# Scaling the expert weights on GpSimd and ScalarE instead of VectorE, in a fused graph and mixture-of-experts kernel

## The chip, the core and the metric

The kernel runs on one core of a Trainium2 chip. The metric is device time in microseconds (us); the kernel before takes 981.35 us, the median of three runs (981.24 to 983.45). TensorE (PE in the views) multiplies matrices, VectorE (DVE), ScalarE (ACT) and GpSimd (POOL) work on tiles of 128 partitions in the memory SBUF, and SyncE (SP) issues transfers; PSUM is the memory that TensorE writes.

## What is computed

`x` is 4096 tokens by 256, `adj` a 4096 x 4096 matrix. There are eight experts, of which each token takes two.

```python
# graph stage
head = (adj > 0) / max(sqrt(sum((adj > 0)**2, -1)), 1e-12)
inc = adj + head
x = x + (inc @ layernorm(x)) / sum(inc, -1)
# expert stage
flat = layernorm(x)
top_vals, top_idx = top_k(softmax(flat @ router_w + router_b), 2)
comb = einsum("tk,tke->te", top_vals / sum(top_vals), onehot(top_idx))
hidden = relu(einsum("td,edf->etf", flat, w1) + b1)
eout = einsum("etf,efd->etd", hidden, w2) + b2
x = x + einsum("te,etd->td", comb, eout)
```

## The kernel before

**Graph stage (up to about 554 us).** A loop runs over 32 tiles of 128 adjacency rows; `t` is the tile, `u = t % 4` its place in a group of four, `i = t // 4` the group. A tile has four column groups `g` of 1024 columns. For each group, ScalarE counts the positive entries (`count`, L835), VectorE adds the head (`incidence`, L1035, inputs `mask` and `adj_tiles`, both in SBUF), TensorE transposes it into PSUM (L1317), ScalarE takes the high part (`split_hi`, L847), VectorE the low part (`split_lo`, L1050, one input in PSUM), and TensorE multiplies both with the normalised tokens (L1332, L1337). The tile's end is worked on while the next tiles run: `part` (GpSimd, L747), residual and statistics (VectorE, L1059, L1065), `normalise` (VectorE, L1082), its high and low parts (ScalarE L870, GpSimd L753), and routing in batches of four tiles by short VectorE steps, such as L1167 and L1169 in `take_second`. GpSimd scatters routed rows by indirect transfers (L764).

**The weights.** Beside this, in each group `i` of four tiles, one expert's two weight matrices are prepared, 128 x 2048 each, in halves `h` of 1024 columns. SP loads `w_in` (L641), ScalarE sums the squares (L893), TensorE and ScalarE make the norm, VectorE turns it into a column `w_scale` (`weight_scale`, L1089 to L1092). Then, in the kernel before:

- VectorE multiplies `w_in` by `w_scale` in place (`scale_weights`, L1098), one half at `g = 3` of an even tile and one at `g = 0` of the next;
- ScalarE rounds the half to fp16, `w_parts[:, 0]` (`high_weights`, L909);
- GpSimd subtracts, which gives the low part `w_parts[:, 1]` (`split_weights`, L740), both halves one after the other, ahead of its next tile's `part`;
- SP stores both parts to `split_weights` in DRAM (`store_weights`, L646), then loads the next `w_in`.

The first matrix (`which = 0`) is scaled at `u = 2` and split by GpSimd while tile `u = 3` runs; the second at the next group's `u = 0`, and split while `u = 1` runs. All engines run their instructions in the order written; semaphores order them against each other. The signals here are `w_scale_ready`, `w_scaled`, `w_hi_ready`, `w_parted`, `w_stored`. `wait_apart` on GpSimd is a wait followed by an increment of another semaphore.

**Expert stage (from about 584 us).** The last routing steps and small tables run on VectorE, SP and ScalarE clear the ends of the expert regions (`clear_end`, from `pad_rows`), SP loads the split weights (L304) and the routed tokens (L323), and TensorE runs 36 tiles of 256 tokens through both products (L455, L470). The sixteenth matrix is scaled and split while this starts.

Of the kernel before, what the change touches and what calls it, by code (L numbers as in the profile page):

```python
# [5 lines left out]
ALU = mybir.AluOpType  # L6
ACT = mybir.ActivationFunctionType
AX_X = mybir.AxisListType.X
F32 = mybir.dt.float32
# [7 lines left out]
P = 128  # L17
# [12 lines left out]
def is_static(v):  # L30
    return isinstance(v, int)


def wait(eng, semaphore, value):


    if is_static(value) and value <= 0:
        return
    eng.wait_ge(semaphore, value)


def gnn_moe_kernel(nc, x, adj, router_w, router_b, w1, b1, w2, b2, out):
    N, D = x.shape
    E, _, F = w1.shape
# [10 lines left out]
    with ctx:  # L55
        def sb(name, shape, dt, stack=ctx):
            return stack.enter_context(nc.sbuf_tensor(name, shape, dt))
# [4 lines left out]
        def sem(name):  # L62
            return ctx.enter_context(nc.semaphore(name))

        W = F * D // P
        WH = W // 2
# [77 lines left out]
        w_both = sb("w_both", [P, 2], F32)  # L144
        w_sum = sb("w_sum", [P, 1], F32)
        w_cut = sb("w_cut", [P, 1], F32)
        w_scale = sb("w_scale", [P, 1], F32)


        stats = sb("stats", [P, 2, XCH, 6], F32)  # L150
# [32 lines left out]
        w_parts = sb("w_parts", [P, 2, W], F16, st2)  # L183
# [3 lines left out]
        with ExitStack() as st1:  # L187
            x_in = sb("x_in", [P, 4, XCH, D], F32, st1)

        w_in = sb("w_in", [P, 2, W], F32, st2)  # L190
# [35 lines left out]
        w_squared, w_total, w_rooted, w_norm_ready, w_cut_ready, w_scale_ready = (  # L226
            sem("w_squared"), sem("w_total"), sem("w_rooted"), sem("w_norm_ready"), sem("w_cut_ready"),
            sem("w_scale_ready"))
# [461 lines left out]
        def wait_apart(pool, semaphore, value):  # L690

            if is_static(value) and value <= 0:
                return
            pool.wait_ge(semaphore, value)
            pool.sem_inc(pool_waited, 1)

        @block.gpsimd
        def _(pool):
# [36 lines left out]
            def split_weights(e, which):  # L735
                n = e * 2 + which
                for h in range(2):
                    cols = slice(h * WH, (h + 1) * WH)
                    wait_apart(pool, w_hi_ready, n * 2 + h + 1)
                    nc.gpsimd.tensor_tensor(w_parts[:, 1, cols], w_in[:, which, cols], w_parts[:, 0, cols], ALU.subtract  # L740
                                            ).then_inc(w_parted, 1)

# [63 lines left out]
        def _(act):  # L806
# [95 lines left out]
            def high_weights(e, which, h):  # L902

                n = e * 2 + which
                act.wait_ge(w_scaled, n * 2 + h + 1)
                if h == 0:
                    wait(act, w_stored, n * 16)
                cols = slice(h * WH, (h + 1) * WH)
                nc.scalar.activation(w_parts[:, 0, cols], w_in[:, which, cols], ACT.Copy).then_inc(w_hi_ready, 1)  # L909

            def weights(u, i, g):

# [79 lines left out]
        def _(dve):  # L992
# [92 lines left out]
            def weight_scale(e, which):  # L1085

                n = e * 2 + which
                dve.wait_ge(w_rooted, n + 1)
                nc.vector.tensor_scalar(w_norm[:, which, bass.ds(e, 1)], w_root[:], TINY, None, ALU.max).then_inc(w_norm_ready, 1)  # L1089
                nc.vector.tensor_scalar(w_cut[:], w_root[:], TINY, 1.0 / W_TOP, ALU.max, ALU.mult).then_inc(w_cut_ready, 1)  # L1090
                dve.wait_ge(w_cut_ready, n + 1)
                nc.vector.reciprocal(w_scale[:], w_cut[:]).then_inc(w_scale_ready, 1)  # L1092

            def scale_weights(e, which, h):

                dve.wait_ge(w_scale_ready, e * 2 + which + 1)
                cols = w_in[:, which, h * WH:(h + 1) * WH]
                nc.vector.tensor_scalar(cols, cols, w_scale[:, 0:1], None, ALU.mult).then_inc(w_scaled, 1)  # L1098

            def router(t, u):  # L1100
                dve.wait_ge(logits_psum, t + 1)
# [111 lines left out]
            def step(t, u, i):  # L1213
                start = is_static(t) and t == 0
                behind = lambda k: not is_static(t) or t >= k
                ahead = lambda k: not is_static(t) or t + k < NT
                for g in range(GROUPS):
                    if start and g <= 1:
                        for c in (2 * g + 4, 2 * g + 5):
                            ln_stats(c)  # L1220
                    split_lo(t, u, g)
                    if start and g <= 1:
                        incidence(t, u, g + 2)
                        for c in (2 * g + 4, 2 * g + 5):
                            ln_norm(c)
                    if start:
                        if g == 2:
                            degree(t, u)
                            head_scale(1, 1)
                        if g == 3:  # L1230
                            head_scale2(1, 1)
                            degree2(t, u)
                            incidence(1, 1, 0)
                            incidence(1, 1, 1)
                        continue
                    if g == 0:
                        if u == 3 or (u == 1 and (not is_static(i) or i >= 1)):
                            scale_weights(i if u == 3 else i - 1, 0 if u == 3 else 1, 1)
                        incidence(t, u, 2)
                        if behind(3):  # L1240
                            if u == 3 and (not is_static(i) or i >= 1):
                                dve.wait_ge(route, (i - 1) * STEPS + 6)
                            router(t - 3, (u + 1) % 4)
                    if g == 1:
                        residual(t - 1, u - 1)
                        incidence(t, u, 3)
                        row_stats(t - 1, u - 1)
                        dve.wait_ge(x2_stats, t)
                        if ahead(1):
                            head_scale(t + 1, u + 1)  # L1250
                        moments(t - 1)
                    if g == 2:
                        if ahead(1):
                            head_scale2(t + 1, u + 1)
                        degree(t, u)
                        if ahead(1):
                            incidence(t + 1, u + 1, 0)
                        degree2(t, u)
                        norm_scale(t - 1)
                        if u == 2:  # L1260
                            weight_scale(i, 0)
                        if u == 0:
                            weight_scale(i - 1, 1)
                    if g == 3:
                        if u % 2 == 0:
                            scale_weights(i if u == 2 else i - 1, 0 if u == 2 else 1, 0)
                        if ahead(1):
                            incidence(t + 1, u + 1, 1)
                        normalise(t - 1, u - 1)
                    batches(u, g, i)  # L1270
# [25 lines left out]
            take_second(two[1], lastf[1], either_last[:, 1, :, :], (b + 1) * STEPS)  # L1296
            find_places(two[1], lastf[1], tr_ps[:, 1, 0:(BT // 2 + 1) * E], slot_last[:, :, two[1]], b + 1)
            dve_tables(dve)
            scale_weights(E - 1, 1, 0)
            scale_weights(E - 1, 1, 1)  # L1300
            dve_experts(dve)

        @block.tensor
# [139 lines left out]
```

## Time and profile before

| | |
|---|---|
| median of three runs | 981.35 us |
| the profiled execution, its own time | 979.81 us |
| its span, first to last instruction | 978.0 us |
| TensorE busy, matmuls | 891.8 us (91%) |
| VectorE busy | 652.4 us (67%) |
| ScalarE busy | 627.6 us (64%) |
| GpSimd busy | 349.5 us (36%) |
| mean granted TensorE clock | 0.974 of full speed |

The span is what the views below divide up; the execution's own time has 1.8 us more around it. Busy shares are means over both stages, and matmuls are pipelined, so a busy TensorE need not be at its peak.

### The profile page before, as it was taken

How to read it: one execution, taken by the hardware profiler on the slowest of the kernel's cores; microseconds unless marked ns; L12 is line 12 of the kernel's file. 1: busy time of each engine (PE TensorE's matmuls, PEld its weight loads, DVE VectorE, ACT ScalarE, POOL GpSimd, SP SyncE). 2: the span in 40 equal slices, each digit the busy share in tenths (PEclk: the TensorE clock that was granted, in tenths of full speed). 3: DMA queues.
4: the chain of work that ended last, by engine and by line, in shares of the span. 5: the costliest groups of instructions: out<-in, count | busy, mean ns of one | idle time of the engine just before them, and what ended most of it. 6: DMA issues, size and time to landing. Idle time of an engine off the chain costs nothing.

```text
span 978.0 us, 22673 instructions
## 1 busy us (share of the span) xinstructions
PE 891.8 (91%) x6796; PEld 793.2 (81%) x6797; DVE 652.4 (67%) x1368; ACT 627.6 (64%) x1120; POOL 349.5 (36%) x262
## 2 busy tenths in 40 slices
PE   0699999999999999999998719999999999999994
PEld 0589988988888888888887608888888888888883
DVE  5768789899998998999987833434434434434432
ACT  5778777877777687768783417566566466466561
POOL 4402133534534445335352641242233232232232
PEclk9999999999999999999999959999999999999997
DMA  6974767577665866686624489953333333333352
GB/s 238 237 297 162 280 223 262 205 272 264 248 228 218 310 222 242 219 296 232 255 108 130 152 279 272 338 131 55 51 50 53 50 50 54 51 48 54 46 78 36
DMA packets 114759, 170.99 MB, mean 175 GB/s; under 512 B 62800, under 2 KB 102288, under 8 KB 106384
## 3 DMA queue, kind: packets, MB, share of 16 engines
q1 hardware_dynamic: 91040, 142.89, 44.5%
q0 software_dynamic: 13440, 18.36, 10.9%
q10 hardware_dynamic: 10224, 9.03, 2.8%
q8 instruction: 32, 0.52, 0.2%
q14 instruction: 23, 0.19, 0.1%
HBM read 114.23 MB, written 45.79 MB: 164 GB/s over the span
## 4 chain that ended last, share of the span: by engine, by line
PE 73%; DVE 9%; ACT 7%; issue 6%; DMA 2%; SPq 1%; ACTq 1%; POOL 0%; DVEq 0%; POOLq 0%
PE h_ps L455 20%; PE y_ps L470 19%; PE acc_ps L1332 17%; PE acc_ps L1337 9%; PE tr_ps L1317 7%; DVE adj_tiles L1035 3%; ACT mask L835 3%; ACT inc_hi L847 3%; DVE inc_lo L1050 2%; PE lg_ps L1361 1%; DMA expert_rows<-pad_rows 1%; DVE second L1167 1%; DVE stats L1003 1%; DVE tok L1082 1%; ACT w_junk L893 0%
## 5 line engine op out<-in xcount | busy, mean ns | idle before, releaser
L1332 PE MATMUL acc_ps<-cur,inc_hi 128*128 128x512 f32 x1024 | 373.2, 401 | 4.8 <-DVE inc_lo L1050 4.8
L1337 PE MATMUL acc_ps<-cur,inc_lo 128*128 128x256 f32 x1024 | 292.6, 291 | 14.8 <-DVE inc_lo L1050 14.8
L506 ACT ACTIVATE rows<-h_ps,b_scaled,relu_scale 128x256 f32<-128x256 f32 x288 | 142.4, 559 | 148.8 <-PE h_ps L455 148.4
L1332 PEld LDWEIGHTS acc_ps<-cur,inc_hi 128*128 128x128 f32 x1024 | 195.4, 191 | 45.2 <-DVE inc_lo L1050 6.6
L455 PE MATMUL h_ps<-x_t,w_resident 128*128 128x256 f16 x1728 | 196.8, 275 | 20.4 <-DMA x_t<-expert_rows 20.4
L1337 PEld LDWEIGHTS acc_ps<-cur,inc_lo 128*128 128x128 f32 x1024 | 196.2, 192 | 18.4 <-DVE inc_lo L1050 17.0
L1035 DVE SCALAR_TENSOR_TENSOR adj_tiles<-mask,rinv,adj_tiles 128x1024 f32<-128x1024 uint8 x128 | 204.8, 1600 | 0.0
L455 PEld LDWEIGHTS h_ps<-x_t,w_resident 128*128 x1728 | 170.2, 98 | 41.3 <-issue 20.5
L470 PE MATMUL y_ps<-w_resident,h_hl 128*128 x1728 | 194.4, 273 | 0.0
L1050 DVE TENSOR_TENSOR inc_lo<-tr_ps,inc_hi 128x1024 fp32r<-128x1024 f32 x128 | 155.8, 1218 | 50.7 <-ACT inc_hi L847 50.2
L544 DVE TENSOR_TENSOR h_hl<-rows,h_hl 128x1024 f16<-128x1024 f32 x72 | 88.2, 1225 | 149.0 <-ACT h_hl L513 143.8
L470 PEld LDWEIGHTS y_ps<-w_resident,h_hl 128*128 128x128 f16 x1728 | 169.0, 98 | 19.6
L847 ACT ACTIVATE inc_hi<-tr_ps 128x1024 fp32r<-128x1024 f32 x128 | 130.4, 1019 | 42.8 <-PE tr_ps L1317 42.8
L1317 PE MATMUL tr_ps<-ident,adj_tiles 128*128 128x128 f32 x1024 | 135.0, 275 | 14.9 <-DVE adj_tiles L1035 14.8
L835 ACT ACTIVATE mask<-adj_tiles,mask_bias 128x1024 uint8<-128x1024 f32 x128 | 146.0, 1141 | 0.0
L1317 PEld LDWEIGHTS tr_ps<-ident,adj_tiles 128*128 128x128 f32 x1024 | 120.0, 142 | 27.7 <-DVE adj_tiles L1035 17.6
L587 POOL DMA_INDIRECT out_dram<-xhl,meta x36 | 58.1, 1614 | 148.9 <-DVE xhl L558 132.7
L747 POOL TENSOR_TENSOR tok<-tok 128x256 f32<-128x256 f32 x32 | 30.6, 956 | 216.7 <-ACT tok L854 216.7
L587 POOL DMA_INDIRECT out_dram<-y_odd,meta x36 | 57.7, 1602 | 129.7 <-DVE y_odd L558 102.5
L740 POOL TENSOR_TENSOR w_parts<-w_in,w_parts 128x1024 f16<-128x1024 f32 x32 | 76.8, 2413 | 10.3 <-ACT w_parts L909 10.2
L764 POOL DMA_INDIRECT expert_rows<-rows,slot_i x56 | 75.0, 1339 | 15.3 <-issue 14.4
L513 ACT ACTIVATE h_hl<-rows 128x1024 f16<-128x1024 f32 x72 | 76.1, 1057 | 2.3
(145 smaller groups left out, 584.8 us busy)
## 6 DMA issues: line engine op xcount, KB each, us to landing
adj_tiles<-in_adj_dram SPq DMA_DIRECT2D x32, 2048.0 KB, 8.2
w_in<-in_L_ffn_w_dram SPq DMA_DIRECT2D x16, 1024.0 KB, 10.3
split_weights<-w_parts SPq DMA_DIRECT2D x16, 1024.0 KB, 8.0
w_resident<-split_weights SPq DMA_DIRECT2D x8, 2048.0 KB, 10.7
x_in<-in_x_dram SPq DMA_DIRECT2D x8, 512.0 KB, 4.8
tok<-in_x_dram SPq DMA_DIRECT2D x32, 128.0 KB, 7.8
out_dram<-tok ACTq DMA_DIRECT2D x32, 128.0 KB, 1.8
rows<-token_inputs SPq DMA_DIRECT2D x7, 514.0 KB, 7.9
```

The source lines that it names most:

```text
L455: m = nc.tensor.matmul(o, w_res[:, bass.ds(e, 1), 0, wh, c * F + f * P:c * F + (f + 1) * P].rearrange("p o f -> p (o f)"), x_t[:, r, xh * ...
L470: m = nc.tensor.matmul(y_ps[:, u, half, :], h_hl[:, u, hh, f, half * P:(half + 1) * P], w_res[:, bass.ds(e, 1), 1, wh, f * D:(f + 1) * D]. ...
L506: nc.scalar.activation(h_f[:, f, :], h_ps[:, f, :], ACT.Relu, bias=b1s[:, bass.ds(e, 1), f], scale=ch[:, bass.ds(e, 1)]).then_inc(relu_rea ...
L544: V.tensor_tensor(h_hl[:, u, 1, fs, :], h_f[:, fs, :], h_hl[:, u, 0, fs, :], ALU.subtract).then_inc(h_lo_ready, 1)
L587: nc.gpsimd.indirect_dma_start(out[:, :], bass.IndirectOffsetOnAxis(ap=meta[:, r, half, 0:1], axis=0), y[u][:, half, :], None, compute_op= ...
L835: nc.scalar.activation(mask[:, u % 2, cols], adj_t[:, u % 4, cols], ACT.Sign, bias=mask_bias[:, 0:1], scale=MASK_SCALE, accum_out=cnt4[:, ...
L847: nc.scalar.activation(inc_hi[:, g % 2, :], tr_ps[:, g % 2, :], ACT.Copy).then_inc(hi_ready, 1)
L1035: nc.vector.scalar_tensor_tensor(a, mask[:, u % 2, g * GW:(g + 1) * GW], rinv[:, u % 2:u % 2 + 1], a, ALU.mult, ALU.add, accum_out=deg4[:, ...
L1050: nc.vector.tensor_tensor(inc_lo[:, g % 2, :], tr_ps[:, g % 2, :], inc_hi[:, g % 2, :].bitcast(F32), ALU.subtract).then_inc(lo_ready, 1)
L1317: m = nc.tensor.transpose(tr_ps[:, g % 2, j * P:(j + 1) * P], adj_t[:, u % 4, (g * GJ + j) * P:(g * GJ + j + 1) * P], ident[:])
L1332: return nc.tensor.matmul(acc, inc_hi[:, g % 2, j * P:(j + 1) * P], cur[:, jc, :, :].rearrange("p h d -> p (h d)"), start=(jc == 0), stop= ...
L1337: return nc.tensor.matmul(acc[:, 0:D], inc_lo[:, g % 2, j * P:(j + 1) * P], cur[:, jc, 0, :], start=False, stop=False)
```

## The change

The multiplication by the scale leaves VectorE. ScalarE multiplies by the scale inside its pass that rounds to the high part (`scale=` takes a column of 128 values); GpSimd multiplies `w_in` in place, half by half, once ScalarE has read it, waits for that and subtracts. `w_scale` has a column for each of the two matrices, and `weight_scale` waits until the split two matrices back is done, since it overwrites its column.

```diff
-        w_scale = sb("w_scale", [P, 1], F32)
+        w_scale = sb("w_scale", [P, 2], F32)
...
                     wait_apart(pool, w_hi_ready, n * 2 + h + 1)
+                    nc.gpsimd.tensor_scalar(w_in[:, which, cols], w_in[:, which, cols], w_scale[:, which:which + 1], None, ALU.mult
+                                            ).then_inc(w_scaled, 1)
+                    wait_apart(pool, w_scaled, n * 2 + h + 1)
                     nc.gpsimd.tensor_tensor(w_parts[:, 1, cols], w_in[:, which, cols], w_parts[:, 0, cols], ALU.subtract
...
-                act.wait_ge(w_scaled, n * 2 + h + 1)
+                act.wait_ge(w_scale_ready, n + 1)
...
-                nc.scalar.activation(w_parts[:, 0, cols], w_in[:, which, cols], ACT.Copy).then_inc(w_hi_ready, 1)
+                nc.scalar.activation(w_parts[:, 0, cols], w_in[:, which, cols], ACT.Copy, scale=w_scale[:, which:which + 1]).then_inc(w_hi_ready, 1)
...
                 n = e * 2 + which
+                wait(dve, w_parted, n * 2 - 2)
...
-                nc.vector.reciprocal(w_scale[:], w_cut[:]).then_inc(w_scale_ready, 1)
-
-            def scale_weights(e, which, h):
-
-                dve.wait_ge(w_scale_ready, e * 2 + which + 1)
-                cols = w_in[:, which, h * WH:(h + 1) * WH]
-                nc.vector.tensor_scalar(cols, cols, w_scale[:, 0:1], None, ALU.mult).then_inc(w_scaled, 1)
+                nc.vector.reciprocal(w_scale[:, which:which + 1], w_cut[:]).then_inc(w_scale_ready, 1)
...
                     if g == 0:
-                        if u == 3 or (u == 1 and (not is_static(i) or i >= 1)):
-                            scale_weights(i if u == 3 else i - 1, 0 if u == 3 else 1, 1)
                         incidence(t, u, 2)
...
                     if g == 3:
-                        if u % 2 == 0:
-                            scale_weights(i if u == 2 else i - 1, 0 if u == 2 else 1, 0)
                         if ahead(1):
...
             dve_tables(dve)
-            scale_weights(E - 1, 1, 0)
-            scale_weights(E - 1, 1, 1)
             dve_experts(dve)
```

GpSimd's queue in the loop over groups, from tile `u = 2` to `u = 3` (`tok` is the tile that holds `part`); before:

```order
L747 TENSOR_TENSOR tok<-tok 128x256 [waits res_loaded0]
L753 TENSOR_TENSOR xhl<-tok,xhl 128x256 [waits xhi_ready]
L694 ISA
L740 TENSOR_TENSOR w_parts<-w_in,w_parts 128x1024 [waits w_hi_ready]
L694 REGISTER_ALU
L740 TENSOR_TENSOR w_parts<-w_in,w_parts 128x1024 [waits w_hi_ready]
L745 REGISTER_ALU
L747 TENSOR_TENSOR tok<-tok 128x256 [waits res_loaded1,part_ready]
```

and with the change (L750 and L756 are the lines 747 and 753, moved down by three):

```order
L750 TENSOR_TENSOR tok<-tok 128x256 [waits res_loaded0]
L756 TENSOR_TENSOR xhl<-tok,xhl 128x256 [waits xhi_ready]
L694 ISA
L740 TENSOR_SCALAR w_in<-w_in,w_scale 128x1024 [waits w_hi_ready]
L743 TENSOR_TENSOR w_parts<-w_in,w_parts 128x1024 [waits w_scaled]
L694 REGISTER_ALU
L740 TENSOR_SCALAR w_in<-w_in,w_scale 128x1024 [waits w_hi_ready]
L743 TENSOR_TENSOR w_parts<-w_in,w_parts 128x1024 [waits w_scaled]
L748 REGISTER_ALU
L750 TENSOR_TENSOR tok<-tok 128x256 [waits res_loaded1,part_ready]
```

Each subtraction has a multiplication ahead of it and waits for that one's signal.

VectorE's queue where tile `u = 3` begins (`rest`, `best` and `rows` are routing's), before:

```order
L1050 TENSOR_TENSOR inc_lo<-tr_ps,inc_hi 128x1024 [waits hi_ready]
L1098 TENSOR_SCALAR w_in<-w_in,w_scale 128x1024 [waits w_scale_ready]
L1035 SCALAR_TENSOR_TENSOR adj_tiles,deg<-mask,rinv,adj_tiles 128x1024
L1242 REGISTER_ALU
L1104 SCALAR_TENSOR_TENSOR logits<-lg_ps,rb 128x8 [waits logits_psum,route]
L1153 TENSOR_REDUCE best<-rest 128x4 [waits route]
```

With the change the row of L1098 is gone and the others follow in the same order; so it is at the three other places of a group.

## Rows read from the trace of the kernel before

**Rows 1.** Waits of TensorE: engine, line, waited for, us in total, times, longest.

```profile
PE acc_ps L1337 <- DVE inc_lo L1050: 14.8, 9, 4.4
PE acc_ps L1332 <- DVE inc_lo L1050: 4.8, 7, 2.6
```

**Rows 2.** Timeline of TensorE: start us, us, instruction; in brackets idle time before, releaser.

```profile
159.73 0.39 PE L1337 MATMUL acc_ps<-cur,inc_lo 128*128 128x256 f32 x1 [0.85 <-DVE inc_lo L1050]
...
287.36 0.39 PE L1337 MATMUL acc_ps<-cur,inc_lo 128*128 128x256 f32 x1 [0.85 <-DVE inc_lo L1050]
...
290.39 1.09 PE L1317 MATMUL tr_ps<-ident,adj_tiles 128*128 128x128 f32 x8
...
327.15 0.50 PE L1332 MATMUL acc_ps<-cur,inc_hi 128*128 128x512 f32 x1 [0.36 <-DVE inc_lo L1050]
...
518.95 0.50 PE L1332 MATMUL acc_ps<-cur,inc_hi 128*128 128x512 f32 x1 [0.37 <-DVE inc_lo L1050]
```

**Rows 3.** Timelines of GpSimd, VectorE and ScalarE, 282 to 291 us (u = 3).

```profile
282.13 0.67 POOL L753 TENSOR_TENSOR xhl<-tok,xhl 128x256 f16<-128x256 f32 x1 [2.18 <-ACT xhl L870]
282.77 3.13 POOL L740 TENSOR_TENSOR w_parts<-w_in,w_parts 128x1024 f16<-128x1024 f32 x1
287.02 2.15 POOL L740 TENSOR_TENSOR w_parts<-w_in,w_parts 128x1024 f16<-128x1024 f32 x1 [1.12 <-ACT w_parts L909]
...
282.19 1.69 DVE L1035 SCALAR_TENSOR_TENSOR adj_tiles<-mask,rinv,adj_tiles 128x1024 f32<-128x1024 uint8 x1
...
284.74 1.21 DVE L1167 TENSOR_TENSOR second<-ranked,first 128x32 f32<-128x32 f32 x1
285.98 0.19 DVE L1169 TENSOR_TENSOR either<-rows,second 128x32 bf16<-128x32 f32 x1
286.09 1.22 DVE L1050 TENSOR_TENSOR inc_lo<-tr_ps,inc_hi 128x1024 fp32r<-128x1024 f32 x1
...
287.41 2.84 DVE L1035 SCALAR_TENSOR_TENSOR adj_tiles<-mask,rinv,adj_tiles 128x1024 f32<-128x1024 uint8 x1
291.44 1.27 DVE L1035 SCALAR_TENSOR_TENSOR adj_tiles<-mask,rinv,adj_tiles 128x1024 f32<-128x1024 uint8 x1
...
285.78 1.06 ACT L909 ACTIVATE w_parts<-w_in 128x1024 f16<-128x1024 f32 x1
```

**Rows 4.** Timelines of GpSimd and VectorE, 320 to 327 us (u = 1).

```profile
320.26 4.28 POOL L740 TENSOR_TENSOR w_parts<-w_in,w_parts 128x1024 f16<-128x1024 f32 x2
...
321.21 4.42 DVE L1035 SCALAR_TENSOR_TENSOR adj_tiles<-mask,rinv,adj_tiles 128x1024 f32<-128x1024 uint8 x1
...
325.56 0.40 DVE L1082 TENSOR_SCALAR tok<-tok,mom_b,rstd_b 128x256 f32<-128x256 f32 x1
325.89 1.21 DVE L1050 TENSOR_TENSOR inc_lo<-tr_ps,inc_hi 128x1024 fp32r<-128x1024 f32 x1
```

**Rows 5.** Groups by line and form: count, busy us, mean ns, idle before.

```profile
L1098 DVE TENSOR_SCALAR w_in<-w_in,w_scale 128x1024 f32<-128x1024 f32 x32 | 23.8, 745 | 0.0
...
L870 ACT ACTIVATE xhl<-tok 128x256 f16<-128x256 f32 x28 | 11.5, 410 | 0.0
...
L822 ACT ACTIVATE cur_f<-x_in,nmr,rstd 128x256 f32<-128x256 f32 x16 | 8.7, 590 | 9.0 <-DVE nmr L1015 8.9
```

**Rows 6.** Timeline of GpSimd at the start: a wait for its own preceding operation.

```profile
0.79 0.20 POOL L699 MEMSET ident<- 128x128 f32 x1 [0.29 <-POOLq L1431]
1.24 0.28 POOL L701 TENSOR_SCALAR_AFFINE_SELECT ident<-ident 128x128 f32<-128x128 f32 x1 [0.24 <-POOL ident L699]
```

**Rows 7.** The stage's end: timelines of GpSimd, VectorE, SP; a window; the chain.

```profile
549.11 4.26 POOL L740 TENSOR_TENSOR w_parts<-w_in,w_parts 128x1024 f16<-128x1024 f32 x2
...
550.14 3.39 DVE L1082 TENSOR_SCALAR tok<-tok,mom_b,rstd_b 128x256 f32<-128x256 f32 x1
...
553.40 0.36 SPq L646 DMA_DIRECT2D split_weights<-w_parts  x1
...
core 0: us, PE busy (x) PEld busy (x) DVE busy (x) ACT busy (x) POOL busy (x), PEclk, DMA share, GB/s
574.00:577.00 3.00, 0.00 (x0) 0.00 (x0) 0.00 (x0) 0.00 (x0) 3.00 (x2) 0.50 1.12 354
...
571.12 8.55 DMA expert_rows<-pad_rows
```

## The prediction

> **What bounds the kernel now.** I read four views, in this order. First who waited for whom on TensorE: in the graph stage its only repeated idle time is for VectorE's low part, 14.8 us in nine waits at L1337 and 4.8 us in seven at L1332 [rows 1]. The reader is to see how little that is. Next TensorE's own timeline: six waits of about 0.85 us, from 159.73 us on, and six of 0.37 us, the last at 518.95 us, one of each kind in a period of four adjacency tiles [rows 2]; the long rest of [rows 1] is the start and one wait near the end. So a period of some 64 us is TensorE work but for 0.85 + 0.37 = 1.2 us, and six periods can give back at most 7.3 us, however much VectorE is relieved.
>
> Third, both vector engines around one such wait [rows 3]. VectorE's L1035 takes 1.27 us where nothing disturbs it, but 1.69 us behind GpSimd's L753 and 2.84 us behind L740; the tiny L1167 takes 1.21 us, ending 0.05 us after L740, and then the low part L1050 starts at 286.09 and TensorE gets it 0.85 us late. So the 0.85 us come from GpSimd's subtraction holding something that a VectorE operation with two inputs in SBUF needs, not from the scale on VectorE. L753 would end at 282.80, yet L1035, whose own time is 1.27, must have started by 282.61: GpSimd gives way about 0.2 us before its shown end. Fourth, the same at the 0.37 us wait [rows 4]: two subtractions back to back hold L1035 for 4.42 us, through both; only then come L1082 and L1050.
>
> **The change, part by part.** *Removed:* 32 multiplications of 745 ns on VectorE [rows 5], 23.8 us busy. No TensorE wait of [rows 2] follows one directly: after each, VectorE waits for ScalarE's next high part anyhow. Price 0. If that cover were gone, 0.75 us four times a period would return, but [rows 2] caps it at 1.2.
>
> *ScalarE's high pass* takes its scale from a column. A 128x256 pass with two such columns (L822) takes 590 ns, one with none (L870) 410 [rows 5], so one column costs 0.09 us, and the pass 1.15 instead of 1.06 us. The pass at 285.78 stands ahead of a high part that VectorE uses only at 290: price 0. At the other wait up to 0.09 us a period may show, 0.5 us in all; the upper end of the range takes it. ScalarE no longer waits for the multiplication, so the high halves are ready earlier, by a wait that nothing else waited for: 0.
>
> *Added to GpSimd:* 32 multiplications of 128x1024, of one input, of length M, which the trace doesn't show. A two-input L753 of 256 columns takes 0.67 us and an L740 of 1024 about 2.14 [rows 3, 4], so 1.9 ns a column and 0.18 fixed. Half of that for one input gives M = 1.15 us. The only one-input operation, 128 columns in 0.28 us [rows 6], gives (0.28 - 0.18) / 128 = 0.8 ns a column and M = 1.0. The upper bound is the subtraction's own 2.14. I take 1.15, and keep 1.0 to 2.14 for the range. It holds VectorE off for M - 0.2. Ahead of each subtraction GpSimd now waits for its own multiplication; the one such wait to be seen leaves a gap of 0.25 us (0.79 + 0.20 to 1.24, [rows 6]), one on ScalarE 0.18 (285.78 + 1.06 to 287.02, [rows 3]). In this gap a waiting VectorE operation gets in. Between a subtraction and the next multiplication there is no such wait, so these two hold VectorE together, as the two subtractions do in [rows 4].
>
> *At the 0.85 us wait* [rows 3]: L1035 ends at 283.85 as before. The multiplication then holds until 284.80 and ends at 285.0, L1167 runs from 284.80 to 285.0, L1169 follows 0.03 later, and the subtraction, not ahead of 285.18, comes behind it. L1050 starts at 285.15 instead of 286.09: the wait is gone, +0.85. Subtraction and second multiplication then hold from 285.2 for 2.12 + 0.95, to 288.3; L1035 (before: 287.41 + 2.84 = 290.25) ends at 289.55, and the transpositions that need it, at 290.39 in [rows 2], are wanted 0.85 earlier, at 289.54. About 0.1 is lost again: +0.75 a period.
>
> *At the 0.37 us wait* [rows 4]: multiplication from 320.26, holding to 321.21, just when L1035 is ready; L1035 to 322.5; subtraction and multiplication hold to 325.57, where L1082 now waits, which ran at 325.56 before. Price 0. The second subtraction ends about 2.1 us later, at some 327.9, ahead of the residual that waits for GpSimd's next addition by little; I take 0.
>
> *Queues.* The scale waits for splits two tensors back: long done, 0. SP's store of the split weights comes about 2 us later, with the adjacency load queued behind it three tiles ahead: 0.
>
> *At the end of the stage* [rows 7] the fifteenth split is followed by work that sets the end. Before, two subtractions held L1082 for 3.39 us from 550.14. Now L1082 gets in after the first multiplication (550.26), but routing's two-input steps then meet subtraction plus multiplication, and the last subtraction up to 556.1, 2.7 us after 553.37 (2 x 1.15 and two gaps of 0.2). The routing steps inside come about 1.5 us later. SP's store, 553.40 before, and the expert loads queued behind it come 2.7 us later, and the transfers run at a DMA share of 1.12 still at 574 to 577, with the padding writes (571.12, 8.55 us) the last before the experts. Lost: between 1.5 and 2.7, I take 2.2. The sixteenth split lies under the experts' start: 0.
>
> **Sum:** 6 x 0.75 - 2.2 = 2.3 us gained. The profiled execution took 979.81 us (span 978.0) and would take 977.5; the median of the runs shown stands 1.5 us higher at 981.35, so I predict **979.0 us**. Differences within 0.3% (2.9 us) can't be told from none here.
>
> **Rivals.** *The multiplication is slow* (slower). At M = 2.14 the first place gains nothing and then loses 1.25 us (hold to 290.25, L1035 to 291.5), the second loses 2.0 (L1082 at 327.55): 3.25 x 6 = 19.5, and at the end two further microseconds, 4.2: 23.7 us, 1005. It turns to a loss from M = 1.3 on: each further 0.1 us counts double at L1082. For it: the only long GpSimd operations of the trace run at that rate. Against: these have two inputs, and 0.8 ns a column in [rows 6]. The Trainium skill's "GPSIMD Engine Reference", section "Elementwise — side-by-side cycle accounting", puts GpSimd at about 2.6 cycles an element against VectorE's one; as an estimate that is 2.2 us here and speaks against the change, while its section "Engine selection" has one-input operations near line rate. No row here shows such a multiplication.
>
> *The race at L1169 is lost* (slower): if the subtraction follows its multiplication by under 0.1 us, L1169 waits to 288.1, L1050 ends at 289.4, TensorE waits 2.9 instead of 0.85. 2.0 x 6 + 2.2 = 14 us, 995. For it: my margin is 0.15 us. Against: both gaps shown are longer.
>
> *GpSimd gives way after every instruction* (faster): then a waiting VectorE operation gets in between a subtraction and the next multiplication too, L1082 at 324.6 instead of 325.56 and L1035 at 287.4 instead of 288.3, all twelve waits go, and 7.3 - 2.2 = 5.1 us are gained: 976.2. For it: L1035 got in behind L753 ahead of L740 [rows 3]. Against: it did not between the two L740 of [rows 4]. The Trainium skill, in "SBUF — State Buffer", section "Who interferes with whom", has the loser of such a contention wait for one whole instruction. On the blocking the trace agrees (4.42 against 1.27 us), on one instruction [rows 4] does not.
>
> *Nothing shows* (981.4): the waits gained are taken back at the next transposition, or the end costs less, since only 1.2 us of each period is to be had. For it: [rows 2].
>
> **How the numbers follow.** Forecast, M between 1.0 and 1.3: 0.42, from 974.5 (6 x 1.2 less little at the end) to 982, of which 0.22 is faster by more than 0.3% and 0.20 within. GpSimd giving way: 0.10, of which 0.09 faster. Slow multiplication: 0.25, of which 0.03 within 0.3%. Lost race: 0.12, all slower. Nothing shows: 0.11, of which 0.10 within and 0.01 faster. Faster 0.32, same 0.34, slower 0.34. The range, 974 to 1000, reaches over the lost race and most of the slow multiplication; the forecast's own is 974.5 to 982.
>
> **What would show it.** In the changed profile: 32 GpSimd multiplications near 1.15 us, where nothing stretches them; no TensorE wait of 0.85 at u = 3, the 0.37 still there; L1169 right behind L1167; L1082 held up behind a subtraction and a multiplication; VectorE 23.8 us less in multiplications; the experts starting some 2 us later against the graph stage's end. Wrong would be: a multiplication above 1.3 us, TensorE waits on L1050 above 2 us, or a period of under 62.7 us, which would mean that TensorE itself had been held by something I didn't see.

## The result, and the profile after

The changed kernel takes **1011.64 us** (median of four runs, 1010.51 to 1012.95), the kernel before 981.62 us beside it: ratio 1.0303, 95% interval 1.0284 to 1.0321. It is slower by 30 us, outside the range of the prediction (974 to 1000) and on the other side of its forecast.

The groups of instructions that the change touches most, in the profile of the kernel after (columns as in [rows 5]):

```profile
L1038 DVE SCALAR_TENSOR_TENSOR adj_tiles<-mask,rinv,adj_tiles 128x1024 f32<-128x1024 uint8 x128 | 182.7, 1428 | 0.0
L740 POOL TENSOR_SCALAR w_in<-w_in,w_scale 128x1024 f32<-128x1024 f32 x32 | 105.6, 3301 | 4.2 <-ACT w_parts L912 3.7
L743 POOL TENSOR_TENSOR w_parts<-w_in,w_parts 128x1024 f16<-128x1024 f32 x32 | 73.0, 2282 | 5.9 <-POOL w_in L740 5.9
```

(L1038 is what L1035 was, L743 what L740 was; L740 is now the multiplication.) The new multiplication takes 3.30 us in the mean, the prediction had 1.15. And VectorE's two-input step, which GpSimd was said to hold off, has become *shorter*: 1428 ns, before 1600. So GpSimd's hold on that step shrank, and still the kernel is slower. TensorE's waits (as [rows 1]):

```profile
PE acc_ps L1329 <- DVE inc_lo L1053: 26.9, 12, 11.6
PE h_ps L455 <- DMA x_t<-expert_rows: 22.6, 1, 22.6
PE tr_ps L1309 <- DVE adj_tiles L1038: 20.5, 8, 12.8
PE acc_ps L1324 <- DVE inc_lo L1053: 9.6, 5, 2.6
PE tr_ps L1365 <- DVE either_last L1167: 8.7, 2, 6.0
```

Against the kernel before these five are 28.7 us longer, and TensorE's busy time 4.7 us (896.5 against 891.8): together 33.4, beside the 33.2 us by which the span grew from one profiled execution to the other (the medians differ by 30.0). The waits for L1053 and L1038 name VectorE in the graph stage, but what made VectorE late? The timelines of GpSimd, VectorE, SP and TensorE at the end of one split at u = 1, in the kernel after (its [rows 4]):

```profile
329.69 2.86 POOL L740 TENSOR_SCALAR w_in<-w_in,w_scale 128x1024 f32<-128x1024 f32 x1
332.74 2.15 POOL L743 TENSOR_TENSOR w_parts<-w_in,w_parts 128x1024 f16<-128x1024 f32 x1 [0.18 <-POOL w_in L740]
334.87 3.81 POOL L740 TENSOR_SCALAR w_in<-w_in,w_scale 128x1024 f32<-128x1024 f32 x1
338.87 2.14 POOL L743 TENSOR_TENSOR w_parts<-w_in,w_parts 128x1024 f16<-128x1024 f32 x1 [0.18 <-POOL w_in L740]
340.97 0.75 POOL L750 TENSOR_TENSOR tok<-tok 128x256 f32<-128x256 f32 x1
342.50 1.84 POOL L767 DMA_INDIRECT expert_rows<-rows,slot_i  x1 [0.15 <-issue]
344.65 0.96 POOL L767 DMA_INDIRECT expert_rows<-rows,slot_i  x1 [0.30 <-issue]
...
334.18 1.79 DVE L1038 SCALAR_TENSOR_TENSOR adj_tiles<-mask,rinv,adj_tiles 128x1024 f32<-128x1024 uint8 x1
341.75 0.48 DVE L1062 SCALAR_TENSOR_TENSOR tok<-acc_ps,rdeg,tok 128x256 f32<-128x256 f32 x1 [2.85 <-POOL tok L750]
342.15 1.28 DVE L1038 SCALAR_TENSOR_TENSOR adj_tiles<-mask,rinv,adj_tiles 128x1024 f32<-128x1024 uint8 x1
353.36 0.19 DVE L1140 TENSOR_REDUCE first<-ranked 128x4 f32<-128x32 f32 x1 [3.00 <-DMA expert_rows<-rows,slot_i]
...
341.29 0.36 SPq L646 DMA_DIRECT2D split_weights<-w_parts  x1
...
343.49 1.09 PE L1309 MATMUL tr_ps<-ident,adj_tiles 128*128 128x128 f32 x8 [0.65 <-DVE adj_tiles L1038]
345.87 0.39 PE L1329 MATMUL acc_ps<-cur,inc_lo 128*128 128x256 f32 x1 [1.29 <-DVE inc_lo L1053]
```

The split lasts from 329.69 to 341.01, 11.3 us, where [rows 4] had 4.28. Behind it on GpSimd's queue stand two things that VectorE needs. *First* the part addition L750: VectorE's residual L1062 waits 2.85 us for it, in all of five groups; the adjacency step queued behind the residual is late, and TensorE waits 0.65 and 1.29 us. *Second* the last two scatters of a batch of routed rows (L767), which are now issued just behind SP's store of the split: VectorE's first-choice step (L1140 and the two behind it) overwrites what they read, and waits 3.00 us for their transfers. These are done 7.7 us after the issue of the second ended (345.61 to 353.36). In the kernel before the scatters were issued from 330.58 on, 5.8 us behind the store (324.82), and VectorE had no such wait there. The DMA share is 0.97 to 1.09 from 345 to 354 us; which of SP's transfers the scatters wait behind was not separated. Near the end of the stage that same wait is much longer, as the kernel has the step three column groups earlier in the last group (at `g = 0` of u = 2): VectorE stands there from 538.2 us on, before the split ahead of the scatters has ended (541.99).

```profile
550.95 0.19 DVE L1140 TENSOR_REDUCE first<-ranked 128x4 f32<-128x32 f32 x1 [12.73 <-DMA expert_rows<-rows,slot_i]
...
552.78 0.58 PE L1329 MATMUL acc_ps<-cur,inc_lo 128*128 128x256 f32 x1 [11.60 <-DVE inc_lo L1053]
```

A period of four tiles takes some 67.4 us (four of them lie between TensorE's waits at 207.82 and 477.29) instead of 63.9 (three lie between the waits at 327.15 and 518.95 in [rows 2]). Four times 3.5, 1.6 in the period before these and about 8 in the last one are 23.6 of the 26.6 us by which the last transposition of the stage is later (573.48, before 546.86); 2.3 more lie ahead of GpSimd's first multiplication (95.67), where the profiled executions differ by as much anyhow (VectorE's first scale step starts at 82.3 to 85.3 us). From there to the first expert product pass 43.3 us instead of 37.4: 5.9 more.

### The profile page after: what moved, and what is told of

Its sections match the earlier page's. It is cut to its first block, busy times and chain, and to the rows that moved or that the text cites. A ratio compares the mean times of both kernels' runs of the same rounds, so it can differ in the third digit from the quotient of the medians.

```text
span 1011.2 us, 22701 instructions
## 1 busy us (share of the span) xinstructions
PE 896.5 (89%) x6796; PEld 797.1 (79%) x6797; DVE 620.7 (61%) x1336; ACT 632.5 (63%) x1120; POOL 440.4 (44%) x294
## 4 chain that ended last, share of the span: by engine, by line
PE 64%; POOL 11%; issue 8%; DVE 7%; DMA 6%; ACT 2%; ACTq 0%; POOLq 0%; SPq 0%; DVEq 0%
PE h_ps L455 19%; PE y_ps L470 18%; PE acc_ps L1324 13%; PE acc_ps L1329 7%; PE tr_ps L1309 6%; POOL w_in L740 5%; DMA expert_rows<-rows,slot_i 4%; POOL expert_rows L767 4%; DVE adj_tiles L1038 2%; DVE inc_lo L1053 1%; DMA expert_rows<-pad_rows 1%; POOL tok L750 1%; ACT mask L838 1%; POOL w_parts L743 1%; PE lg_ps L1353 1%
## 5 line engine op out<-in xcount | busy, mean ns | idle before, releaser
L1053 DVE TENSOR_TENSOR inc_lo<-tr_ps,inc_hi 128x1024 fp32r<-128x1024 f32 x128 | 155.9, 1218 | 68.9 <-ACT inc_hi L850 68.8
L1038 DVE SCALAR_TENSOR_TENSOR adj_tiles<-mask,rinv,adj_tiles 128x1024 f32<-128x1024 uint8 x128 | 182.7, 1428 | 0.0
L740 POOL TENSOR_SCALAR w_in<-w_in,w_scale 128x1024 f32<-128x1024 f32 x32 | 105.6, 3301 | 4.2 <-ACT w_parts L912 3.7
L750 POOL TENSOR_TENSOR tok<-tok 128x256 f32<-128x256 f32 x32 | 25.1, 783 | 177.6 <-ACT tok L857 177.6
L767 POOL DMA_INDIRECT expert_rows<-rows,slot_i x56 | 73.0, 1303 | 15.4 <-issue 15.1
```

Source lines behind the costliest of these rows:

```text
L740: nc.gpsimd.tensor_scalar(w_in[:, which, cols], w_in[:, which, cols], w_scale[:, which:which + 1], None, ALU.mult).then_inc(w_scaled, 1)
L1038: nc.vector.scalar_tensor_tensor(a, mask[:, u % 2, g * GW:(g + 1) * GW], rinv[:, u % 2:u % 2 + 1], a, ALU.mult, ALU.add, accum_out=deg4[:, ...
L1053: nc.vector.tensor_tensor(inc_lo[:, g % 2, :], tr_ps[:, g % 2, :], inc_hi[:, g % 2, :].bitcast(F32), ALU.subtract).then_inc(lo_ready, 1)
```

## The experiments

**Two theories.** *Queue theory:* GpSimd works in order; the multiplications make what stands behind them late, and VectorE waits for that. *Port theory*, which the prediction's sum and its slow rival used: the multiplications hold off VectorE's operations on SBUF, instruction by instruction. Line numbers below differ by a few from kernel to kernel; the operation's name tells which it is.

### What part of the change costs, and what its relief is worth

```diff
-nc.gpsimd.tensor_scalar(w_in[:, which, cols], ..., w_scale[:, which:which + 1], None, ALU.mult).then_inc(w_scaled, 1)
-wait_apart(pool, w_scaled, n * 2 + h + 1)
```

> The kernel after, but GpSimd does not multiply: the low part is the unscaled weight minus the scaled high part, so the stored low parts are not the reference's; all else, ScalarE's scaling and the later scale wait included, is as in the kernel after. Queue theory (GpSimd's 32 multiplications of 2.85 us make what stands behind them on GpSimd late) and port theory (they hold VectorE off its SBUF operands) both put the whole loss on the multiplications: 974 to 984 us, with the 0.85 us waits of TensorE at u = 3 as before. If the loss lay in ScalarE's scaled pass or in the scale's wait for the split two tensors back, it would stay above 1000 us.

Measured: 981.28 us, ratio 0.9996 (0.9987 to 1.0006). The 30 us are the multiplications'. And with VectorE relieved of 23.8 us and nothing put in their place, the kernel gains nothing: price 0 for the removal was right.

```diff
+nc.gpsimd.tensor_scalar(w_in[:, which, cols], w_in[:, which, cols], ones_f[:, 0:1], None, ALU.mult).then_inc(w_again, 1)
+wait_apart(pool, w_again, n * 2 + h + 1)
 nc.gpsimd.tensor_tensor(w_parts[:, 1, cols], ...)
```

> The kernel before, with VectorE's multiplication kept, and GpSimd in addition multiplying the half by a column of ones, in place, ahead of each subtraction. Nothing is relieved and the same work is added to GpSimd. If relieving VectorE of 23.8 us is worth nothing, as the prediction priced it, the time is the kernel after's, 1009 to 1015 us, by the queue theory and by the port theory alike. If the relief was worth something that the loss hides, the time is above 1016 us.

Measured: 1016.2 us, ratio 1.035 (1.0326 to 1.0374). Once GpSimd is late, VectorE's relief is worth some 4.6 us: small, but not nothing.

### How the loss grows with GpSimd's time

```diff
-nc.gpsimd.tensor_scalar(w_in[:, which, cols], w_in[:, which, cols], ...
+nc.gpsimd.tensor_scalar(w_in[:, which, h * WH:h * WH + WH // 2], w_in[:, which, h * WH:h * WH + WH // 2], ...
```

> The kernel after, with GpSimd multiplying only the first 512 columns of each half of 1024; the other 512 stay unscaled in the low part, so the stored low parts are not the reference's. A multiplication should take about 1.5 us. Queue theory: the part addition then is 2.8 us instead of 5.7 us later than before; it was ahead of its use by a little, so more than half of the loss comes back, 985 to 993 us. Port theory: the loss goes with the multiplied columns, half of it stays, 994 to 1000 us.

Measured: 982.39 us, ratio 1.0003 (0.999 to 1.0017): the *whole* loss is gone with half of the columns, more than either theory had. The split at u = 1 in this kernel's timeline of GpSimd, and VectorE's residual behind one:

```profile
380.05 1.57 POOL L740 TENSOR_SCALAR w_in<-w_in,w_scale 128x512 f32<-128x512 f32 x1
381.81 2.47 POOL L743 TENSOR_TENSOR w_parts<-w_in,w_parts 128x1024 f16<-128x1024 f32 x1 [0.18 <-POOL w_in L740]
384.26 1.60 POOL L740 TENSOR_SCALAR w_in<-w_in,w_scale 128x512 f32<-128x512 f32 x1
386.04 2.73 POOL L743 TENSOR_TENSOR w_parts<-w_in,w_parts 128x1024 f16<-128x1024 f32 x1 [0.18 <-POOL w_in L740]
...
327.20 0.48 DVE L1062 SCALAR_TENSOR_TENSOR tok<-acc_ps,rdeg,tok 128x256 f32<-128x256 f32 x1 [0.22 <-POOL tok L750]
524.18 0.58 PE L1329 MATMUL acc_ps<-cur,inc_lo 128*128 128x256 f32 x1 [9.21 <-DVE inc_lo L1053]
```

The split takes 8.7 us and the residual waits 0.22 us: just on time. All of the 0.85 and 0.37 us waits of [rows 2] are gone, some 7 us, as the prediction hoped for a short multiplication; but the wait near the end is 9.21 us instead of 3.68 and the routing's end longer by 3.4, which takes it back.

```diff
+for k in range(0 if is_static(e) and e == E - 1 and which == 1 else 7):
+    nc.gpsimd.memset(spare[:], 0.0).then_inc(w_again, 1)
+    wait_apart(pool, w_again, n * 14 + h * 7 + k + 1)
 nc.gpsimd.tensor_tensor(w_parts[:, 1, cols], ...)
```

> The kernel before, with seven memsets of a spare 128 x 128 tile on GpSimd ahead of each subtraction but the last two, each waited for. Nothing of the weights is multiplied or read there. If seven take about 2.8 us, as the multiplication does: queue theory 1005 to 1016 us (GpSimd is as late as in the kernel after); port theory (the multiplication's reading holds VectorE) 981 to 988 us. VectorE keeps its multiplication.

Measured: 996.2 us, ratio 1.0151 (1.013 to 1.0171), between the two ranges, but seven memsets with their waits took 2.5 us, not 2.8 (the split 9.35 us, 388.73 to 398.08). The residual waits 0.80 us, the first-choice step 1.1 to 1.6, and near the end 11.83: the waits of the kernel after, from a delay that reads and multiplies nothing. VectorE keeps its own multiplication here. One part of the loss is not the queue's: at u = 3 TensorE waits 1.6 to 1.9 us instead of 0.85, as the delayed subtraction (352.42 to 354.56) now holds VectorE's short step L1172 from its start (2.06 us at 352.55). That is 0.9 of the 1.0 us by which the period grew.

```diff
-nc.gpsimd.tensor_scalar(w_in[:, which, cols], w_in[:, which, cols], w_scale[:, which:which + 1], None, ALU.mult
+nc.gpsimd.tensor_tensor(w_in[:, which, cols], w_in[:, which, cols], w_scale[:, which:which + 1].broadcast_to([P, WH]), ALU.mult
```

> The kernel after, with GpSimd's multiplication written as an operation of two tensors, the second one the scale column broadcast along the 1024 columns. If two-input operations of 1024 columns all take GpSimd about 2.1 us, as its subtractions do, the split is 1.4 us shorter: queue theory, between the full multiplication (1011.6 us) and the half one (1.57 us, 982.4): 992 to 1002 us. If it takes 2.85 us or more, as after or worse.

Measured: 997.89 us, ratio 1.0161 (1.0133 to 1.0189). The same product from a two-input operation is faster, 1.89 us at the least, and the split takes 10.0 us. By the length of the split at u = 1, whatever GpSimd does in it:

| kernel | split at u = 1, us | residual waits, us | period, us | time, us |
|---|---|---|---|---|
| before | 4.28 | 0 | 63.9 | 981.6 |
| half multiplied | 8.7 | 0.22 | 62.4 | 982.4 |
| delay only | 9.35 | 0.80 | 64.9 | 996.2 |
| broadcast | 10.0 | 1.49 | 65.9 | 997.9 |
| after | 11.3 | 2.85 | 67.4 | 1011.6 |

The time is flat up to about 8.7 us and rises by 29 us in the next 2.6. The flat part is a sum: with half multiplied, the period is 1.5 us shorter, while the last group and the way to the experts are 6.5 us longer. Such a knee fits a queue with a deadline. But VectorE's own work differs between the rows too, so the table alone does not rule out a hold on VectorE; the next runs, which change only GpSimd's order, do.

### What waits behind the split

Here `between` is GpSimd's next part addition, which is taken out of its own place:

```diff
 for h in range(2):
+    if h == 1 and between is not None:
+        between()
     wait_apart(pool, w_hi_ready, n * 2 + h + 1)
```

> The kernel after, with GpSimd's next part addition (the tile's end that VectorE's residual waits for) put between the first subtraction and the second multiplication: at u = 1 in each group, and for the last group's first matrix too. GpSimd's work and its time beside VectorE stay the same; only the order on GpSimd changes. Queue theory: the addition is about 5 us earlier, TensorE's waits after the late residual (0.65 and 1.29 us, seven groups) and that near the end go, 993 to 1004 us. Port theory: as after, 1009 to 1014 us.

Measured: 1017.94 us, ratio 1.0362 (1.0339 to 1.0385): *slower* than the change itself, against both theories as they stood then. Timelines of GpSimd, VectorE and TensorE in this kernel:

```profile
336.92 0.91 POOL L752 TENSOR_TENSOR tok<-tok 128x256 f32<-128x256 f32 x1 [0.78 <-ACT tok L864]
344.54 1.04 POOL L769 DMA_INDIRECT expert_rows<-rows,slot_i  x1 [0.16 <-issue]
...
354.78 0.18 DVE L1147 TENSOR_REDUCE first<-ranked 128x4 f32<-128x32 f32 x1 [4.69 <-DMA expert_rows<-rows,slot_i]
...
356.61 0.79 PE L1331 MATMUL acc_ps<-cur,inc_hi 128*128 128x512 f32 x1 [2.93 <-DVE inc_lo L1060]
```

And a window behind that wait (length, TensorE busy, granted clock, DMA share, GB/s):

```profile
357.00:360.00 3.00, 3.00 (x11) 0.50 0.63 219
```

The split starts at 330.93 here and at 329.69 in the kernel after. Counted from there, the addition comes 5.3 us earlier, and the residual waits for it no more. But VectorE then reaches the first-choice step 1.5 us earlier, while the second scatter's issue ends 0.9 later and the step can start no earlier (23.9 us behind the split's start, 23.7 in the kernel after): it waits 4.69 instead of 3.00 us. TensorE waits 2.93 instead of about 1.8, and behind the longer wait its granted clock is 0.50 (1.2 GHz; 1.00 from 354 to 360 us in the kernel after). The first wait had hidden part of the second. So it was this run that showed the second user of the queue. The next two take it away, alone and with the first.

```diff
 if u == 0:
-    scatter_rows(i - 2, 3, 6)
-if u == 1:
-    scatter_rows(i - 2, 6, 8)
+    scatter_rows(i - 2, 5, 8)
 if u == 3 and not last and (not is_static(i) or i >= 1):
-    scatter_rows(i - 1, 0, 3)
+    scatter_rows(i - 1, 0, 5)
```

> The kernel after, with GpSimd's last two routed-row scatters of each batch taken out of its u = 1: it issues five at u = 3 and three at u = 0 (before: three, three and two at u = 1). Queue theory, now with two users behind the split at u = 1: VectorE's residual waits 2.85 us for the part addition, and one tile later its first-choice step waits 3.0 us (12.7 in the last group) for the transfers of the two scatters, issued some 6 us later than before and directly behind the store of the split. Then this edit takes the second away: TensorE's 1.8 us in five groups and most of the 11.6 us near the end go, the 0.65 and 1.29 us after the residual stay: 990 to 997 us. Port theory: scatters are no part of it, 1009 to 1013 us.

Measured: 987.06 us, ratio 1.0061 (1.0044 to 1.0077): 24.6 us come back, a little more than expected. The first-choice step waits no more, in no group and not near the end; the residual's 2.85 us and TensorE's 0.65 and 1.29 stay in each group.

> The kernel after with both edits: the part addition between the first subtraction and the second multiplication (as in the run that did this alone), and the two scatters taken out of u = 1. GpSimd still does 32 multiplications of 2.85 us and 32 subtractions, each of which may hold VectorE. Queue theory with two users: both waits of VectorE go, and the time comes near the kernel before's, 980 to 988 us, the rest at the end of the stage. Port theory: 1005 to 1015 us. If it is above 1000 us a third user of GpSimd's queue (the store of the split, for which ScalarE's next high part waits) has taken over.

(Its diff is the two above together.) Measured: 978.48 us, ratio 0.9971 (0.9959 to 0.9984), better than expected. With 32 multiplications of the same kind and the same work beside VectorE, the loss is gone. TensorE's largest waits in this kernel:

```profile
PE h_ps L455 <- DMA x_t<-expert_rows: 24.4, 1, 24.4
PE tr_ps L1314 <- DVE adj_tiles L1043: 14.9, 3, 12.8
PE acc_ps L1334 <- DVE inc_lo L1058: 11.2, 9, 4.4
PE tr_ps L1370 <- DVE either_last L1172: 7.5, 2, 4.8
```

One wait of 0.66 us a period is left, less than [rows 2] had; the graph stage ends earlier than in the kernel before (last transposition 538.50, before 546.86), and the way to the experts is 6.7 us longer (44.1 against 37.4).

> The kernel before, with only the two scatters of u = 1 issued at u = 3 and 0 instead: what this edit is worth by itself, without the change. Queue theory: in the kernel before only one wait of VectorE is for these transfers (3.85 us, near the end), so up to 3.7 us of TensorE's wait there go: 977 to 981 us. So of the 24.6 us that the same edit gave back to the kernel after, some 20 were the change's own. If the edit were simply good for 20 us anywhere, it would come out near 960 us.

Measured: 977.43 us, ratio 0.9954 (0.9938 to 0.9971). The same edit gives the kernel before 4.2 us, the wait of 3.68 near the end; the other 20 us that it gave the kernel after were the change's own. How the loss divides between the two users hangs on the order: the earlier addition alone cost 6 us, and behind the earlier scatters it gives 8.6. And against this control the change with both users out of its way is no loss and no gain: 978.5 and 977.4, from neighbouring runs of the kernel before that agree.

### The price of GpSimd's operations

Seven operations on a dead tile at the end of the kernel before, in short:

```diff
+a, o = w_late[:, 0:1024], w_late[:, 1024:2048]
+G.memset(w_late[:], 1.0)
+G.tensor_scalar(o, a, ones_f[:, 0:1], None, ALU.mult)
+G.tensor_scalar(o[:, 0:256], a[:, 0:256], ones_f[:, 0:1], None, ALU.mult)
+G.tensor_scalar(o, a, 1.0, None, ALU.mult)
+G.tensor_copy(o, a)
+G.tensor_tensor(o, a, o, ALU.subtract)
+G.tensor_tensor(o, a, ones_f[:, 0:1].broadcast_to([P, 1024]), ALU.mult)
```

> The kernel before, with seven GpSimd operations on a dead tile at the very end, one after the other, each waited for: memset of 128 x 2048 in place of nothing; multiplication by a column over 1024 and over 256 columns; multiplication by a constant over 1024; copy of 1024; subtraction of two tensors of 1024; multiplication with the column broadcast, 1024. Durations are what is wanted. If the column operand sets the multiplication's 2.85 us, the constant takes 1.0 to 1.3 us as the prediction had for one input; if GpSimd's elementwise multiplication is slow in itself, the constant takes 2.8 us too. The subtraction should take 2.1 us.

The timeline of GpSimd at the end of this kernel, in that order:

```profile
974.23 1.80 POOL L603 MEMSET w_late<- 128x2048 f32 x1 [2.80 <-DMA out_dram<-y_odd,meta]
976.14 2.85 POOL L604 TENSOR_SCALAR w_late<-w_late,ones_f 128x1024 f32<-128x1024 f32 x1
979.08 0.93 POOL L605 TENSOR_SCALAR w_late<-w_late,ones_f 128x256 f32<-128x256 f32 x1
980.10 2.77 POOL L606 TENSOR_SCALAR w_late<-w_late 128x1024 f32<-128x1024 f32 x1
982.93 1.04 POOL L607 COPY w_late<-w_late 128x1024 f32<-128x1024 f32 x1
984.05 2.34 POOL L608 TENSOR_TENSOR w_late<-w_late 128x1024 f32<-128x1024 f32 x1
986.47 1.89 POOL L609 TENSOR_TENSOR w_late<-w_late,ones_f 128x1024 f32<-128x1024 f32 x1
```

The column is not what costs (2.85 against 2.77 with a constant): it is the multiplication by a scalar. A copy takes 1.04 us, which is what the prediction's two estimates for "one input" gave; the multiplication of one input by a scalar takes longer than either operation of two inputs.

### A version that beats both

GpSimd's `split_weights` and its calls are taken out, and VectorE does, at `g == 0` and `g == 3` of the odd tiles (it scaled one half at `g == 3` of the even tile before, one at `g == 0`):

```diff
+dve.wait_ge(w_hi_ready, n * 2 + h + 1)
+nc.vector.scalar_tensor_tensor(w_parts[:, 1, cols], w_in[:, which, cols], w_scale[:, which:which + 1], w_parts[:, 0, cols],
+                               ALU.mult, ALU.subtract).then_inc(w_parted, 1)
```

> No split on GpSimd at all: ScalarE scales inside its high part pass, and VectorE computes the low part in one operation, w_in times the scale minus the high part, at the two places of a period where it scaled before. VectorE trades 32 multiplications of 0.75 us for 32 two-input operations of about 1.3 us. If GpSimd's hold on VectorE's two-input operations is what makes the 0.85 and 0.37 us waits of the kernel before, they go, as does the 3.4 us hold near the end: 971 to 977 us. If VectorE's 17 us more show on the path: 981 to 990 us.

Measured: 969.68 us, ratio 0.9873 (0.9857 to 0.989), a little better than expected. VectorE takes 1.28 us for scale and subtraction in one (32 of them, 1274 to 1285 ns), and TensorE has none of the waits of [rows 2] left: the subtractions' hold on VectorE, the prediction's reading of [rows 3], is real (without GpSimd's multiplications and VectorE's, but with the subtractions, these waits stayed). One is left near the end, here in TensorE's timeline and with the window behind it:

```profile
519.15 0.58 PE L1327 MATMUL acc_ps<-cur,inc_lo 128*128 128x256 f32 x1 [4.38 <-DVE inc_lo L1037]
```

```profile
520.00:525.00 5.00, 5.00 (x19) 0.51 0.27 95
```

> As the fused VectorE version, with the two scatters of u = 1 issued at u = 3 and 0. By the queue theory the wait of 3.7 us near the end, which the kernel before has too (VectorE's first-choice step there waits 3.85 us for the scatters' transfers), goes: 2 to 4 us below the fused version alone. If that wait is hidden by another: equal to it.

Measured: **962.06 us**, ratio 0.9796 (0.978 to 0.9812), 7.6 us below the fused version alone and not 2 to 4. The wait of 4.38 us is gone, and with it the five microseconds behind it at a granted clock of 0.51, in which TensorE does half of its work: 4.4 + 2.5, and the slice before them at 0.81 some more.

## Why the prediction was wrong, step by step

- **The size of M is the term that failed.** "Half of that for one input gives M = 1.15", with the subtraction's 2.14 as upper bound: measured 2.85 where nothing stretches it. Both were drawn from other operations: a two-input one halved, and the one-input L701 [rows 6], which is no multiplication. The estimate of 2.2 us beside it, from the Trainium skill's "GPSIMD Engine Reference", section "Elementwise — side-by-side cycle accounting", was nearer. That section gives the 2.6 cycles for an operation of two inputs, and there the trace agrees (the subtraction's 2.14 us); for the multiplication it does not, and 2.85 us decides. The bound of a cost that no row shows should have been left open upwards.
- **The queue step failed with it.** "The second subtraction ends about 2.1 us later, ... ahead of the residual that waits for GpSimd's next addition by little; I take 0." At the M assumed that holds: the prediction's 327.9 is 3.4 us later than before (320.26 + 4.28), and at 1.57 us, 4.4 later, the residual waits 0.22 us. At 2.85 us GpSimd's end is 7 us later and the little was used up. The prediction named the scale, the store and the addition as users of the queue, but not the scatters: moving these alone gave back 24.6 us, 20 more than in the kernel before.
- **The slow rival had the right cause and the wrong mechanism.** It priced a long multiplication by what it holds off on VectorE, 3.25 us a period and a loss from M = 1.3 on. The measured 3.5 us a period agrees by accident: the 3.25 stood for M = 2.14 and grows with M, at 1.57 the period is 1.5 us shorter and not longer, and with M unchanged the two changes of order take the loss away.
- **"It holds VectorE off for M - 0.2" was wrong for the two-input step.** In the kernel after L1038 ran undisturbed inside a multiplication, and a later two-input step met the subtraction:

```profile
290.28 2.86 POOL L740 TENSOR_SCALAR w_in<-w_in,w_scale 128x1024 f32<-128x1024 f32 x1
293.32 2.15 POOL L743 TENSOR_TENSOR w_parts<-w_in,w_parts 128x1024 f16<-128x1024 f32 x1 [0.18 <-POOL w_in L740]
...
291.87 1.27 DVE L1038 SCALAR_TENSOR_TENSOR adj_tiles<-mask,rinv,adj_tiles 128x1024 f32<-128x1024 uint8 x1
293.98 1.54 DVE L1165 TENSOR_TENSOR second<-ranked,first 128x32 f32<-128x32 f32 x1
```

  The one-input L1085 it does hold (0.86 us at 331.84, 0.41 at 349.94). L1165 (L1167 before) still comes too late at u = 3, ends with the subtraction, and TensorE's 0.85 us at 296.94 stay. That is not the rival of the lost race: the gap ahead of the subtraction is 0.18 us and not under 0.1, and the wait is 0.85 us and not 2.9.
- **"These two hold VectorE together" was wrong.** L1038 at 334.18 got in between L743 and the next L740, and the multiplication is the one that shows 3.81 instead of 2.86 us. So VectorE's operations lengthen GpSimd's queue further. The Trainium skill, "SBUF — State Buffer", section "Who interferes with whom", says that the order of issue decides which of the two blocks. This pair agrees (3.81 us for the later multiplication); the L1038 at 291.87, issued inside a multiplication and not held, does not.
- **Right:** the removal's price of 0 (981.28 us with nothing put in its place), ScalarE's pass (1.15 us), the gap ahead of the subtraction (0.18). In the run with both edits a period takes 63.15 us (five of them lie between the waits at 144.25 and 459.98), the 0.75 less that the forecast had for a short multiplication, but by another order of work.
- **The cap of 1.2 us a period was too low.** With no wait of TensorE left a period takes 62.0 us in the fused version, and 62.4 with half multiplied: 1.9 and 1.5 less than 63.9, and under the 62.7 that the prediction had named as a sign of being wrong. TensorE's busy time falls with the waits, from 62.8 us of a period (335.60 to 399.60 before) to 62.0 (333.90 to 395.90 fused), at a granted clock of 1.00 in both; why is not shown.
- **The stage's end** was put at 2.2 us and is 5.9. Here the path was right and M was the error again: the fifteenth split takes 10.3 us (before 4.26), and SP's store behind it goes out 12.4 us after the last transposition (before 6.5):

```profile
585.90 0.36 SPq L646 DMA_DIRECT2D split_weights<-w_parts  x1
```

  In each of the fourteen kernels of this case the first expert product starts 30.6 to 31.1 us after the issue of that store, be it 4.6 us after the last transposition (fused) or 13.5 (both edits). The residual's wait for GpSimd there (3.48 us, at 586.59) does not carry it: with both edits that wait is gone, and the way to the experts is 6.7 us longer all the same.

## What to carry to other kernels

Before work is put on an idle engine, list what stands behind it on that engine's queue, its transfers included, with the slack of each: a share of 36% busy said nothing here about a slack of some 4.2 us at one place in a period. If the price of an operation shows in no row, take no neighbour of another kind as its upper bound; one measurement of 1024 columns decides. And where a small change of order gives back far more than the wait that it aims at, look for a second user of the same queue.

## What was not expected of the hardware

GpSimd's operation with one tensor and a scalar takes 2.85 us for 128x1024 fp32, its copy 1.04, its product with a broadcast column 1.89: the form decides, not the number of inputs. And a wait of TensorE costs more than itself where the granted clock falls behind it: after 2.93 us at 357 to 360 us, and after 4.38 us at 520 to 525 us, it was 0.50 and 0.51. It does not fall each time: in the kernel after, behind waits of 0.63, 1.28 and 2.21 us, it is 1.00 from 205 to 225 us. And without waits, at a granted clock of 1.00, a period takes 1.9 us less than one whose waits add up to 1.2.
